# Spreading the routing weights of two expert pairs with two matmuls on two 64-row strips

### Which function is being tuned?

```python
scores = sigmoid(x @ gate_w.T)                       # 16 experts
# two groups of four out of four, then the best four experts of those
topk_weight = take_along_axis(scores, topk_idx, axis=1)
topk_weight = topk_weight / (topk_weight.sum(-1, keepdims=True) + 1e-20) * 2.5
g = einsum('th,eih->eti', x, gate_proj)              # i = 64
u = einsum('th,eih->eti', x, up_proj)
inter = silu(g) * u
expert_out = einsum('eti,ehi->eth', inter, down_proj)
y = einsum('tkh,tk->th', expert_out[topk_idx, arange(T)[:, None]], topk_weight)
out = y + (silu(x @ sh_gate.T) * (x @ sh_up.T)) @ sh_down.T
```

### Which lines change?

The routing weights are stored twice side by side, so that after the transposition the same rows lie at partitions 0 to 63 and at 64 to 127 (16 rows for each of four parts, the fourth zero). The matrix pick is built for both halves. The weights of pairs 2q and 2q + 1 are spread by two matmuls of 64 rows each, given to the upper and the lower half of the array, the first into ps_att, the second into ps_b. ps_b otherwise holds the transposed output of a step until VectorE has added it up, which the first two spreads of a step now wait for. Both matmuls stand where the spread of pair 2q stood. The three operations of GpSimd that write the parts write them twice.

```diff
-        wparts = sb("wparts", [P, NT, 4, 32], BF16)
+        wparts = sb("wparts", [P, NT, 2, 4, NE], BF16)
...
-                for q in range(3):
-                    select(pick[32 * q:32 * q + 32, :, :, :], ALU.not_equal, 0, [[-2, NP], [-1, 2], [0, I]], 1.0).then_inc(const_ready, 1)
-                    pool.wait_ge(const_ready, made())
-                nc.gpsimd.memset(wparts[:, :, :, :], 0.0).then_inc(const_ready, 1)
+                for q in range(4):
+                    for part in range(2 - q % 2):
+                        select(pick[32 * q:32 * q + 32, :, :, :], ALU.not_equal, -NE * part,
+                               [[-2, NP], [-1, 2], [0, I]], 1.0).then_inc(const_ready, 1)
+                        pool.wait_ge(const_ready, made())
+                nc.gpsimd.memset(wparts[:, :, :, :, :], 0.0).then_inc(const_ready, 1)
...
-                tt(wparts[:, :, 0, 0:NE], weight[:, :, :], zeros[:, :, :], ALU.add).then_inc(route_chain, 1)
+                both = [P, NT, 2, NE]
+                nothing = zeros[:, :, :].unsqueeze(2).to_broadcast(both)
+                tt(wparts[:, :, :, 0, :], weight[:, :, :].unsqueeze(2).to_broadcast(both), nothing, ALU.add
+                   ).then_inc(route_chain, 1)
...
-                tt(inter[p % 3][:, :], gated[(k.parity + p) % 2][:, :], ps_att[:, :], ALU.mult).then_inc(inter_ready, 1)
+                tt(inter[p % 3][:, :], gated[(k.parity + p) % 2][:, :], (ps_att, ps_b)[p % 2][:, :], ALU.mult).then_inc(inter_ready, 1)
...
-            def spread_weight(k, p):
-
-                if p == 0:
+            def spread_weights(k, q):
+
+                if q == 0:
                     pe.wait_ge(wpartsT_ready, k.count(1, 0))
-                pe.wait_ge(inter_ready, k.lag(NP + 1, p))
-                mm(ps_att[:, :], pick[:, p, :, :].rearrange("p a n -> p (a n)"), wpartsT[1 - k.parity][:, :],
-                   start=True, stop=True).then_inc(spread_done, 1)
+                    pe.wait_ge(result_ready, k.lag(1, 0))
+                pe.wait_ge(inter_ready, k.lag(NP + 1, 2 * q))
+                for strip, bank in enumerate((ps_att, ps_b)):
+                    rows = slice(I * strip, I * strip + I)
+                    mm(bank[:, :], pick[rows, 2 * q + strip, :, :].rearrange("p a n -> p (a n)"),
+                       wpartsT[1 - k.parity][rows, :], start=True, stop=True, tile_position=(I * strip, 0)
+                       ).then_inc(spread_done, 1)
...
                 up(k, 0)
-                spread_weight(k, 0)
+                spread_weights(k, 0)
...
-                    if p < NP:
-                        spread_weight(k, p)
+                    if p % 2 == 0 and p < NP:
+                        spread_weights(k, p // 2)
```

More of the change, by code:

```diff
@@ L620, in split_weights @@
                 pool.wait_ge(route_chain, k.count(POOL_OPS, 1))
-                tt(wparts[:, :, 0, 0:NE], weight[:, :, :], zeros[:, :, :], ALU.add).then_inc(route_chain, 1)
+                both = [P, NT, 2, NE]
+                nothing = zeros[:, :, :].unsqueeze(2).to_broadcast(both)
+                tt(wparts[:, :, :, 0, :], weight[:, :, :].unsqueeze(2).to_broadcast(both), nothing, ALU.add
+                   ).then_inc(route_chain, 1)
                 pool.wait_ge(route_chain, k.count(POOL_OPS, 2))
-                tt(rest[:, :, :], weight[:, :, :], wparts[:, :, 0, 0:NE], ALU.subtract).then_inc(route_chain, 1)
+                tt(rest[:, :, :], weight[:, :, :], wparts[:, :, 0, 0, :], ALU.subtract).then_inc(route_chain, 1)
                 pool.wait_ge(route_chain, k.count(POOL_OPS, 3))
-                tt(wparts[:, :, 1, 0:NE], rest[:, :, :], zeros[:, :, :], ALU.add).then_inc(route_chain, 1)
+                tt(wparts[:, :, :, 1, :], rest[:, :, :].unsqueeze(2).to_broadcast(both), nothing, ALU.add
+                   ).then_inc(route_chain, 1)
                 pool.wait_ge(route_chain, k.count(POOL_OPS, 4))
-                tt(rest2[:, :, :], rest[:, :, :], wparts[:, :, 1, 0:NE], ALU.subtract).then_inc(route_chain, 1)
+                tt(rest2[:, :, :], rest[:, :, :], wparts[:, :, 0, 1, :], ALU.subtract).then_inc(route_chain, 1)
                 pool.wait_ge(route_chain, k.count(POOL_OPS, 5))
-                tt(wparts[:, :, 2, 0:NE], rest2[:, :, :], zeros[:, :, :], ALU.add).then_inc(wparts_ready, 1)
+                tt(wparts[:, :, :, 2, :], rest2[:, :, :].unsqueeze(2).to_broadcast(both), nothing, ALU.add
+                   ).then_inc(wparts_ready, 1)
             def ffn_first(k):
@@ L1489, in transpose_wparts @@
                     last = nc.tensor.transpose(ps_att[:, :].bitcast(BF16)[:, t * P:(t + 1) * P],
-                                               wparts[:, t, :, :].rearrange("p a n -> p (a n)"), identb[:, :])
+                                               wparts[:, t, :, :, :].rearrange("p s a n -> p (s a n)"), identb[:, :])
                 last.then_inc(wparts_tr_done, 1)
```

### What does the profiler show before the change?

One profiled execution on the slowest core, in us unless ns is written; L12 is line 12 of the kernel. 1 busy time (PEld: TensorE's weight loads), 2 busy tenths in 40 slices (PEclk: granted clock), 3 DMA queues, 4 the chain that ended last, 5 costly groups with the idle time before them and its releaser, 6 DMA issues.

```text
span 892.1 us, 26601 instructions
## 1 busy us (share of the span) xinstructions
PE 802.1 (90%) x9713; PEld 589.8 (66%) x9713; DVE 640.4 (72%) x2037; ACT 408.1 (46%) x765; POOL 173.3 (19%) x290
## 2 busy tenths in 40 slices
PE   3399898898997989979988799999999999999998
PEld 2277677676876768767777566666666666666664
DVE  6867677676785867858773677777787777777774
ACT  2266566565674757647666233223223222233222
POOL 7412111120112201221111211222222122211200
PEclk9589899998999989989999799999999999999999
DMA  4222112220222122221120111100111111110000
GB/s 127 61 75 86 41 49 87 86 78 24 74 86 86 40 63 73 86 66 56 54 86 14 60 36 36 35 23 12 35 35 35 35 35 35 35 35 24 24 13 12
DMA packets 53323, 45.90 MB, mean 51 GB/s; under 512 B 10976, under 2 KB 42992, under 8 KB 53232
## 3 DMA queue, kind: packets, MB, share of 16 engines
q1 hardware_dynamic: 53232, 44.50, 16.5%
HBM read 27.44 MB, written 17.04 MB: 50 GB/s over the span
## 4 chain that ended last, share of the span: by engine, by line
PE 76%; DVE 11%; issue 6%; ACT 4%; DMA 2%; SPq 0%; POOL 0%; DVEq 0%; ACTq 0%; POOLq 0%
PE ps_c L1518 12%; PE ps_att L1334 10%; PE ps_sc L1311 5%; PE ps_max L1500 4%; PE ps_max L1502 4%; PE ps_max L1501 4%; PE ps_att L1510 4%; PE ps_max L1283 4%; PE ps_sc L1501 3%; PE ps_sc L1502 3%; PE ps_sc L1500 3%; DVE chunkmax L885 3%; PE ps_b L1239 2%; PE ps_c L1362 2%; PE ps_b L1348 2%
## 5 line engine op out<-in xcount | busy, mean ns | idle before, releaser
L775 ACT ACTIVATE kdiag<-ps_max 128x512 f32<-128x512 f32 x144 | 86.0, 597 | 223.9 <-PE ps_max L1502 184.8
L885 DVE TENSOR_REDUCE chunkmax<-ps_max 128x16 f32<-128x512 f32 (+1 forms) x256 | 155.2, 648 | 40.9 <-PE ps_max L1265 40.9
L688 ACT ACTIVATE probs<-ps_sc 128x512 f32<-128x512 f32 (+1 forms) x256 | 132.1, 568 | 78.0 <-PE ps_sc L1265 77.8
L1334 PE MATMUL ps_att<-probs,vdiag 128*64 128x160 f32 (+4 forms) x2048 | 122.6, 273 | 3.3 <-ACT probs L688 3.1
L1518 PE MATMUL ps_c<-kdiag,wd 128*128 128x512 f32 x256 | 125.4, 592 | 0.0
L1334 PEld LDWEIGHTS ps_att<-probs,vdiag 128*64 128x64 f32 x2048 | 115.3, 138 | 11.1 <-ACT probs L688 7.3
L1311 PE MATMUL ps_sc<-qstack,kdiag 128*128 128x160 f16 (+4 forms) x1024 | 97.1, 223 | 23.4 <-issue 22.9
L1311 PEld LDWEIGHTS ps_sc<-qstack,kdiag 128*128 128x128 f16 x1024 | 69.3, 100 | 45.7 <-issue 35.9
L1113 DVE TENSOR_TENSOR kdiag<-kdiag,ps_sc 128x512 f32<-128x512 f32 x128 | 87.3, 682 | 12.6 <-PE ps_sc L1502 8.4
L1121 DVE TENSOR_TENSOR kdiag<-kdiag,ps_att 128x512 f32<-128x512 f32 x128 | 87.2, 682 | 10.7 <-PE ps_att L1510 7.0
L1283 PE MATMUL ps_max<-hl,qdiag 32*128 32x160 f16 (+4 forms) x1024 | 50.7, 219 | 33.4 <-DVE chunkmax L885 26.6
(11 more groups left out here) (153 smaller groups left out, 1420.7 us busy)
## 6 DMA issues: line engine op xcount, KB each, us to landing
qk_scratch<-hl SPq DMA_DIRECT2D x32, 256.0 KB, 2.4
qstack<-qk_scratch SPq DMA_DIRECT2D x48, 128.0 KB, 2.7
kstack<-qk_scratch SPq DMA_DIRECT2D x48, 128.0 KB, 3.0
xin<-in_L_attn_x_dram SPq DMA_DIRECT2D x16, 256.0 KB, 3.6
x_scratch<-x SPq DMA_DIRECT2D x16, 256.0 KB, 3.8
xin<-x_scratch SPq DMA_DIRECT2D x16, 256.0 KB, 2.8
xres<-x_scratch SPq DMA_DIRECT2D x16, 256.0 KB, 2.8
out_dram<-result SPq DMA_DIRECT2D x16, 256.0 KB, 2.2
```

The costliest lines, as they stand in the source:

```text
L688: nc.scalar.activation(probs[s % 4][:, at:at + BANK_COLS[h]], ps_sc[h][:, 0:BANK_COLS[h]], ACT.Exp, scale=SCALE).then_inc(probs_ready, 1)
L775: nc.scalar.activation(silu[slot][rows, :], ps_max[slot][rows, :], ACT.Silu).then_inc(silu_ready, 1)
L885: nc.vector.tensor_reduce(chunkmax[:, 2 * pair + m, at:at + CHUNKS[h]], ps_max[m][:, 0:BANK_COLS[h]].rearrange("p (n k) -> p n k", k=KB), ...
L1334: last = mm(ps_att[64 * gi:64 * gi + 64, gp * S + q0:gp * S + q0 + width], vdiag[p][:, (b * NB + m) * G + g, :], probs[(2 * u + gi) % 4][: ...
```

### How long did it take before?

| | before |
|---|---|
| time, median of 3 runs | 893.09 us (893.0 to 902.63) |
| the profiled execution's own time | 893.77 us |
| its span | 892.1 us |
| PE (TensorE matmul) busy | 802.1 us, 90% |
| PEld (TensorE weight load) busy | 589.8 us, 66% |
| DVE (VectorE) busy | 640.4 us, 72% |
| ACT (ScalarE) busy | 408.1 us, 46% |
| POOL (GpSimd) busy | 173.3 us, 19% |
| granted TensorE clock, mean | 0.958 |

### Did it help?

New time over old: 1.0061, so slower.

The kernel after the change takes 901.82 us (median of 20 runs, 898.19 to 907.92), the kernel before 895.84 us (20 runs, 892.45 to 903.85). The ratio is 1.0061, with a 95% interval of 1.0036 to 1.0087: slower by about 5.5 us, where 885.5 us was predicted. The profiled execution of the kernel after took 907.29 us, with a span of 905.3 us.

A forecast was written before the change was run, and what follows sets the result against it. TensorE was taken to bound the expert stage except where VectorE's products hold it. Savings of 11 us, less losses of 3 to 6 us, led to a likeliest time of 885.5 us, range 880.5 to 893.5.

The forecast's parts named there:

- One full spread costs about 0.23 us: Expert stage, TensorE: 512 columns take about 0.23 us, so a pair side by side saves that, four times a step.
- Two row strips run side by side, as in the attention: Expert stage, TensorE: both spreads overlap, as attention matmuls took 0.24 us where one after the other needs about 0.40.
- Each pair of spreads may lose 0.05 to 0.1 us: Expert stage, four pairs a step: loss by a late second matmul or the change of strips, 3 to 6 us in all.
- that of expert pair 1 saves nothing: Expert stage, spread of pair 1: no saving, since TensorE's wait for VectorE's product 1 takes it up.
- those of pairs 3, 5 and 7 save 0.23 us each: Expert stage, TensorE: these three spreads save 0.69 us a step, 11 us in all.
- GpSimd's doubled copies and the wait for VectorE's sum in the other bank are free: Expert stage: the copies end before TensorE wants them, and the sum ends before the first spread; no cost.
- two matmuls one after the other and a wait: Expert stage, strongest opposing case: no overlap, first matmul waits for the sum, 0.1 us lost a pair, 899 us.

### Why was the prediction wrong?

The prediction was 885.5 us, a gain; the kernel became slower by 0.61%, about 5.5 us. The main cause is the change of the array's shape. Going from the full array to 64-row strips and coming back costs TensorE 0.29 us a visit. A visit with one 64-row spread cost 0.51 us where a spread on the full array cost 0.22 us, and a visit with two side by side 0.52 us. The change makes four visits a step, each replacing two full spreads of 0.44 us together: 0.08 us lost instead of 0.22 won, wherever no other wait covers it. With the strips alone taken out, and the pairs kept, the step of 512 tokens fell from 24.53 to 24.31 us (24.22 in the kernel before). The price itself is measured. How it comes about is read from the rows: at all 64 visits no weight load was done ahead, neither on the way in nor on the way out, while the load of a full spread in the second half of a step ran 0.38 to 0.43 us ahead of it. No run changed the loads alone.

Point by point:

- One full spread costs about 0.23 us, by the distance of starts: right, 0.22 us.
- Two row strips run side by side, as in the attention: right. They started 0.01 us apart, and put on one strip one after the other they took 0.22 us more a pair. The attention's rows were read from inside a run of strip matmuls, though, and tell nothing of its two ends.
- Each pair of spreads may lose 0.05 to 0.1 us, by a second matmul that starts late or by the change of strips: this is the term that failed, and no row of the prediction stood behind it. The second matmul was not late, and the change of shape cost 0.29 us, three to six times the term. With that number four pairs cost 4 x 0.52 = 2.08 us a step where eight spreads had cost 8 x 0.22 = 1.76, and the sum has the other sign.
- Of the spreads moved to an earlier place, that of expert pair 1 saves nothing, as a wait takes it up, and those of pairs 3, 5 and 7 save 0.23 us each: the stretches between two pairs' gate and up matmuls that lost their spread did become shorter, by 0.24, 0.26, 0.22 and 0.22 us. What the first of them won was gone at the next pair, where TensorE waits for VectorE's product of pair 1. Not foreseen was that this wait also grows: whatever the first visit of a step costs in excess delays the up matmuls of pair 1 and with them that product. It started 0.19 us later in the kernel after, and still 0.13 us later with both spreads on the full array, where the step stayed 0.10 us longer than before.
- GpSimd's doubled copies and the wait for VectorE's sum in the other bank are free: right for the copies, since with them alone the step stayed at 24.22 us. The wait was not isolated by a run, but in the trace of the kernel after the sum ended at 608.48 us and the spreads began at 609.26, after the up matmuls.
- On the other side, two matmuls one after the other and a wait give 899 us: the measured 901.82 us is near that by luck, as the strips did overlap and the cost was another.
- The sum started from 893.09 us, the median of three runs; twenty runs gave 895.84. So 2.75 of the 16.3 us between the forecast and the measured time lie in the start value.

The 0.31 us a step is thus accounted for, to rounding, by 0.22 us that go with the strips (0.07 to 0.09 us at the first, third and fourth visit; at the second the wait for VectorE hides them) and 0.10 us that stay with the pairs on the full array; 16 steps make 5.0 us of the measured 5.5. These 0.10 us come from two passes one after the other ahead of pair 1. In the kernel after the costly visit stands in their place, so they would not be paid beside it if a visit were free; that is argued from the traces, not run.

The price could be read before the change. The shared expert's down projection is 64 rows deep. In the trace of the kernel before, the six passes ahead of it took 2.66 us where six times 0.43 is 2.58, and its own two passes took 1.06 us where two passes of a full pair took 0.86: 0.28 us too much. With zero rows added so that it filled the array, those 0.29 us went away.

### What carries over to other kernels?

A matmul of fewer rows between full ones pays for entering and leaving (0.29 us here, more than a whole 512-column pass of 0.22 us), so two side by side at a time, saving one pass, lose. By these numbers a visit on two strips that replaces four full passes would win a little (0.29 + 2 x 0.22 = 0.73 us for 0.88, an estimate, not run); more strip matmuls in a row would share one price, by the same estimate, and a single narrow matmul among full ones may be cheaper with zeros added to fill the rows. When a trace is read for such a price, look for a place where the shape already changes, measure the distance from the matmul before it to the second one behind it, and compare it with the same stretch on the full array. A weight load that starts together with its matmul was not done ahead, but that alone is no loss: half of the full-array spreads of the kernel before (62 of 128) show it, 31 of them with no wait named.

### What did the runs show of the hardware that was not expected?

- The price is the same whether one or two matmuls run in the strips (0.51 and 0.52 us a visit). It splits in two: 0.09 us on entering (from the down projection to the spreads it took 0.95 us with strips and 0.86 without) and 0.20 us on leaving.
- Within a strip a load is done ahead: the second spread on the same strip followed after 0.22 us with its load 0.21 us ahead.
- No strip has to be named for this: a matmul of 64 rows without a tile position pays it too.
- 128 rows with half of them zero cost no more than 64: a pass of the full array took 0.21 to 0.22 us for 512 columns, and so did one on 64 rows.
